# Softmax norms split between GpSimd and VectorE by step, and a head's leaky ReLU as one ScalarE operation

### What does this kernel compute?

```python
def gat_layer(x, graph, W, b):
    h = x @ W
    s = jnp.einsum('bnd,bmd->bnm', h, h) * graph
    s = jnp.where(s == 0.0, NEG_INF, s)
    a = jax.nn.softmax(s, axis=2)
    return jnp.einsum('bnm,bmd->bnd', a, h) + b
heads = jax.vmap(lambda W, b: gat_layer(flow_x, graph, W, b))(Wh, bh)   # 8 heads
cat = jnp.moveaxis(heads, 0, 2).reshape(B, N, H * D)
x = jax.nn.leaky_relu(cat, negative_slope=0.01)
out = gat_layer(x, graph, W_out, b_out)
return jax.nn.leaky_relu(out, negative_slope=0.01)
```

### What does the change do?

VectorE norms step 3 of each unit, with a semaphore of its own, and GpSimd steps 0, 1 and 2. ScalarE makes bias and leaky ReLU with one `Prelu` per head and writes `C32`; before, ScalarE made the small side into `CS` and VectorE took the larger of the two. `CS` and `bhS` are gone. Nearly all slots have new values.

```diff
     "late_rows": 0.1, "left": 1.3, "scores": 3.4, "turn": 7.35, ...        (2.8, 1.7, 4.25, 8.1)
     "times_values": 11.85, "add_h2": 13.55, "head_out": 12.65, ...         (12.3, 14.65, 13.55)
     "exps": 5.85, "rectify": 13.95, ...                                    (5.65, cat_small 13.65, cat 14.45)
     "recip": 6.75, "scale_max": 5.05, "norm_last": 10.1, "low_0": 9.4, ... (6.95, 5.0, none, 9.45)
     "negate": 5.85, "norm": 7.85, "halves_2": 8.0, ...                     (5.5, 7.35, 7.65)
...
             def norm(at, l):
                 r = l % RING
-                wait(pool, "s_rec", at.base + l + 1)
-                for e in (0, 1):
-                    last = pool.tensor_scalar(E[:, r, e, :], E[:, r, e, :], rinv[:, r, e:e + 1], P_SCALE,
-                                              ALU.mult, ALU.mult)
-                last.then_inc(S["s_norm"], 1)
+                if l % NB < NB - 1:
+                    wait(pool, "s_rec", at.base + l + 1)
+                    for e in (0, 1):
+                        last = pool.tensor_scalar(E[:, r, e, :], E[:, r, e, :], rinv[:, r, e:e + 1], P_SCALE,
+                                                  ALU.mult, ALU.mult)
+                    last.then_inc(S["s_norm"], 1)
...
-            def cat_small(at, u):
-                wait_at_ends(act, "c_sb", at.ctwice + 2 * u)
+            def rectify(at, u):
+                wait(act, "h2_ps", at.ubase + u - 1)
                 wait(act, "o_ps", at.ubase + u + 1)
                 for e in (0, 1):
                     h = 2 * (u % 4) + e
-                    act.activation(CS[:, e, :], product_of(u)[e], ACT.Identity, bias=bhS[:, h:h + 1], scale=SLOPE)\
-                        .then_inc(S["c_small"], 1)
+                    act.activation(C32[:, u % 2, e, :], product_of(u)[e], ACT.Prelu, bias=bhP[:, h:h + 1],
+                                   alpha=SLOPE).then_inc(S["c_sb"], 1)
...
+            def norm_last(at, u):
+                l = NB * u + NB - 1
+                r = l % RING
+                wait(dve, "s_rec", at.base + l + 1)
+                for e in (0, 1):
+                    last = dve.tensor_scalar(E[:, r, e, :], E[:, r, e, :], rinv[:, r, e:e + 1], P_SCALE, ALU.mult, ALU.mult)
+                last.then_inc(S["l_norm"], 1)
...
-            def cat(at, u):
-                wait_at_ends(dve, "h2_ps", at.ubase + u - 1)
-                for e in (0, 1):
-                    h = 2 * (u % 4) + e
-                    wait(dve, "c_small", at.ctwice + 2 * u + e + 1)
-                    dve.scalar_tensor_tensor(C32[:, u % 2, e, :], product_of(u)[e], bhP[:, h:h + 1], CS[:, e, :],
-                                             ALU.add, ALU.max).then_inc(S["c_sb"], 1)
```

More of the change, by code:

```diff
@@ L30 @@
 Q_SCALE = 2.0 ** -4
-ARENA = 39424
+ARENA = 38400
 SEMAPHORES = """
@@ L39 @@
     xdh xdl xt_even xt_odd
-    y_ps y_hi y_lo s_ps s_max s_neg s_exp s_rec s_norm t_ps p_low p_high masked
-    av_ps u_hi u_lo o_ps bhs c_small c_sb h2_ps h2_hi h2_sb
+    y_ps y_hi y_lo s_ps s_max s_neg s_exp s_rec s_norm l_norm t_ps p_low p_high masked
+    av_ps u_hi u_lo o_ps bhs c_sb h2_ps h2_hi h2_sb
     pm_rows xv2 xvh xvl no_ps g2 lr r1
@@ L50 @@
 LAG = {
[L52 to L63, removed]
+    "late_rows": 0.1, "left": 1.3, "scores": 3.4, "turn": 7.35, "times_values": 11.85, "add_h2": 13.55,
+    "head_out": 12.65, "rows": 8.85,
+    "later_square": 5.35, "later_root": 6.55, "early_square": 15.35, "early_root": 17.75, "double_high": 0.05, "late_relu": 4.95, "high_0": 8.7, "left_high": 2.4, "exps": 5.85, "probs_low": 8.5, "u_high": 12.85,
+    "rectify": 13.95, "keep_high": 15.55, "rows_sb": 10.55,
+    "later_sum": 4.5, "later_var": 11.35, "later_inverse": 9.35, "early_sum": 13.2, "early_var": 16.65, "early_inverse": 18.3, "low_0": 9.4, "rows_low": 11.75, "left_low": 2.65, "norm_last": 10.1, "recip": 6.75, "scale_max": 5.05, "probs_high": 8.6, "u_low": 13.45,
+    "keep_low": 16.5, "take_out": 14.5, "leaky": 15.65,
+    "columns": 6.7, "send": 15.15,
+    "later_center": 16.45, "later_scale": 19.4, "early_center": 14.3, "early_scale": 20.0, "halves_2": 8.0, "double_low": 1.45, "negate": 5.85, "norm": 7.85, "add_x": 17.35,
 }
@@ L106, in build @@
         bhP = sb("bhP", [P, H], F32)
-        bhS = sb("bhS", [P, H], F32)
         GH = sb("GH", [P, H // 2, P], F16)
@@ L148, in build @@
         UH = part(N, F16).rearrange("p (q n) -> p q n", q=2)
+        first_of_ul = top[0]
         UL = part(N, F16).rearrange("p (q n) -> p q n", q=2)
-        first_of_cs = top[0]
-        CS = part(2 * N).rearrange("p (e n) -> p e n", e=2)
         YH = part(N, F16).rearrange("p (q n) -> p q n", q=2)
@@ L180, in build @@
         stat_0 = at(first_of_xv2, NB * 8 * B).rearrange("p (c i k b) -> p c i k b", c=2, i=NB, k=8)
-        stat = at(first_of_cs, NB * 8 * B).rearrange("p (c i k b) -> p c i k b", c=2, i=NB, k=8)
+        stat = at(first_of_ul, NB * 8 * B).rearrange("p (c i k b) -> p c i k b", c=2, i=NB, k=8)
         PS = ctx.enter_context(nc.psum_tensor("PS", [P, 8, N], F32))
@@ L276, in lefts_before, with wait_for_norm @@
             return math.ceil((l + LAG["turn"] - LAG["left"]) / NB)
+        def wait_for_norm(eng, at, l):
+            u, i = at.ubase + l // NB, l % NB
+            if i < NB - 1:
+                wait(eng, "s_norm", (NB - 1) * u + i + 1)
+            else:
+                wait(eng, "l_norm", u + 1)
         def turned(h):
@@ L497, in halves_2 @@
                     wait(pool, "av_ps", at.ubase + u - 1)
-                    wait(pool, "s_norm", at.base + l + 1)
+                    wait_for_norm(pool, at, l)
                     pool.tensor_copy(P16[:, u % 2, 1, 0], E[:, r]).then_inc(S["b2_hi"], 1)
@@ L641, in _ @@
             act.wait_ge(S["ld_b"], LD_B)
-            act.activation(bhS[:, :], bhT[:, :], ACT.Copy, scale=SLOPE * P_SCALE).then_inc(S["bhs"], 1)
             act.activation(bhP[:, :], bhT[:, :], ACT.Copy, scale=P_SCALE).then_inc(S["bhs"], 1)
-            act.wait_ge(S["bhs"], 2)
+            act.wait_ge(S["bhs"], 1)
             def double_high(at, u):
@@ L672, in high_0 @@
                     wait(act, "av_ps", at.ubase + u - 1)
-                    wait(act, "s_norm", at.base + l + 1)
+                    wait_for_norm(act, at, l)
                     act.activation(P16[:, u % 2, 0, 0], E[:, l % RING], ACT.Copy).then_inc(S["b0_hi"], 1)
@@ L737, in _ @@
                       [(left_high, "left_high"), (u_high, "u_high"),
-                       (cat_small, "cat_small"), (keep_high, "keep_high"), (double_high, "double_high"), (late_relu, "late_relu"),
+                       (rectify, "rectify"), (keep_high, "keep_high"), (double_high, "double_high"), (late_relu, "late_relu"),
                        (later_square, "later_square"), (later_root, "later_root")],
@@ L966, in scale_max @@
                 if l % NB in SENT:
-                    wait_at_ends(dve, "s_norm", at.base + l - RING + 1)
+                    wait_for_norm(dve, at, l - RING)
                     if l % NB == SENT[1]:
@@ L981, in recip @@
                 r = l % RING
-                wait_at_ends(dve, "s_norm", k - RING + 1)
+                wait_for_norm(dve, at, l - RING)
                 wait(dve, "s_exp", k + 1)
@@ L1056, in _ @@
             attention(dve, [(scale_max, "scale_max"), (recip, "recip"), (probs_high, "probs_high"), (low_0, "low_0")],
-                      [(left_low, "left_low"), (u_low, "u_low"), (cat, "cat"),
+                      [(left_low, "left_low"), (norm_last, "norm_last"), (u_low, "u_low"),
                        (keep_low, "keep_low"), (later_sum, "later_sum"), (later_var, "later_var"),
                        (later_inverse, "later_inverse")],
-                      [(left_low, "left_low"), (rows_low, "rows_low"), (take_out, "take_out"), (leaky, "leaky"),
+                      [(left_low, "left_low"), (norm_last, "norm_last"), (rows_low, "rows_low"), (take_out, "take_out"), (leaky, "leaky"),
                        (early_sum, "early_sum"), (early_var, "early_var"), (early_inverse, "early_inverse")])
@@ L1293, in turn @@
                 wait(pe, "p_high", k)
-                wait(pe, "s_norm", at.base + l + 1)
+                wait_for_norm(pe, at, l)
                 pe.nop(nofuse=True)
```

### What did one profiled run look like?

The page is one execution under the profiler, slowest core; times in us unless marked ns, Lnnn a source line. Parts: engine busy times, 40 slices in busy tenths (PEclk is TensorE's granted clock), DMA queues, the critical chain, the costliest instruction groups (busy, mean ns, idle before and its releaser), DMA issues.

```text
span 1169.7 us, 29594 instructions
## 1 busy us (share of the span) xinstructions
PE 1009.2 (86%) x10440; PEld 579.3 (50%) x10440; DVE 955.1 (82%) x2275; ACT 821.6 (70%) x1850; POOL 854.0 (73%) x1238
## 2 busy tenths in 40 slices
PE   5986888889888898998989998898989987679986
PEld 5642455445444454454454454544545555466544
DVE  2564899988889988988989898898989978967665
ACT  4334788878867788888888887887878876632322
POOL 2023888888878788888888888888888889841251
PEclk9998999999989999999999999999999999889998
DMA  8001535554455646545545456565564454300011
GB/s 148 2 1 37 91 74 92 94 89 78 87 80 86 96 77 97 96 89 100 85 92 100 83 95 97 82 101 91 80 109 77 89 86 81 64 11 1 1 28 46
DMA packets 343828, 88.06 MB, mean 75 GB/s; under 512 B 342144, under 2 KB 343168, under 8 KB 343680
## 3 DMA queue, kind: packets, MB, share of 16 engines
q1 hardware_dynamic: 340064, 84.10, 42.4%
q10 hardware_dynamic: 3616, 2.07, 0.9%
HBM read 4.33 MB, written 2.10 MB: 5 GB/s over the span
## 4 chain that ended last, share of the span: by engine, by line
POOL 34%; PE 28%; DVE 13%; issue 12%; ACT 10%; DMA 1%; SPq 1%; DVEq 0%; ACTq 0%; POOLq 0%
POOL arena L489 16%; POOL arena L502 7%; PE PS L1171 7%; ACT arena L665 7%; POOL arena L499 4%; PE PS L1141 4%; POOL negm L483 4%; PE PS L1282 4%; DVE arena L975 3%; PE PS L1319 3%; PE PS L1272 3%; PE PS L1300 2%; DVE arena L1006 2%; PE PS L1328 2%; PE PS L1352 2%
## 5 line engine op out<-in xcount | busy, mean ns | idle before, releaser
L665 ACT ACTIVATE arena<-arena,negm 128x512 f32<-128x512 f32 x576 | 409.7, 714 | 145.2 <-POOL negm L483 144.0
L489 POOL TENSOR_SCALAR arena<-arena,rinv 128x512 f32<-128x512 f32 x576 | 426.5, 740 | 91.0 <-DVE rinv L986 51.6
L975 DVE CUSTOM_DVE_ANT_0 arena<-PS,ADJX 128x512 f32<-128x512 f32 x576 | 372.2, 684 | 6.2 <-PE PS L1282 4.8
L1282 PE MATMUL PS<-arena 64*128 64x512 f16 x1728 | 240.4, 382 | 0.0
L1272 PE MATMUL PS<-MASK,IM 64*128 64x512 bf16 x1152 | 178.3, 385 | 40.9 <-DVE mx L975 40.9
L502 POOL TENSOR_TENSOR arena<-arena 128x512 f16<-128x512 f32 x144 | 166.6, 1178 | 6.2
L1282 PEld LDWEIGHTS PS<-arena 64*128 64x128 f16 x1728 | 91.9, 96 | 99.8 <-issue 6.0
L1300 PEld LDWEIGHTS PS<-ident,arena 64*128 64x128 f32 x2304 | 85.3, 141 | 101.6 <-issue 101.6
L483 POOL TENSOR_SCALAR negm<-mx 128x2 f32<-128x2 f32 x288 | 103.8, 360 | 36.5 <-DVE mx L975 12.1
L1300 PE MATMUL PS<-ident,arena 64*128 64x64 f32 x2304 | 104.3, 231 | 30.1 <-POOL arena L489 28.2
L1319 PE MATMUL PS<-arena,X 128*64 128x256 f32 x1024 | 124.6, 385 | 3.5 <-DVE arena L994 2.7
(11 more groups left out here) (136 smaller groups left out, 1451.5 us busy)
## 6 DMA issues: line engine op xcount, KB each, us to landing
arena<-arena SPq DMA_TRANSPOSE x320, 3.1
X<-in_x_dram SPq DMA_DIRECT2D x16, 128.0 KB, 6.4
out_dram<-X SPq DMA_DIRECT2D x8, 256.0 KB, 2.6
arena<-in_adj_dram ACTq DMA_DIRECT2D x1, 1024.0 KB, 6.1
arena<-in_L_gnn_Wh_dram ACTq DMA_DIRECT2D x2, 256.0 KB, 8.1
arena<-in_L_gnn_W_out_dram ACTq DMA_DIRECT2D x1, 256.0 KB, 9.6
arena<-in_L_gnn_weight_dram ACTq DMA_DIRECT2D x2, 80.0 KB, 6.9
arena<-in_L_gnn_net_params_dram SPq DMA_DIRECT2D x2, 32.0 KB, 6.2
```

Source lines behind the costliest of these rows:

```text
L489: last = pool.tensor_scalar(E[:, r, e, :], E[:, r, e, :], rinv[:, r, e:e + 1], P_SCALE, ALU.mult, ALU.mult)
L665: last = act.activation(E[:, r, e, :], E[:, r, e, :], ACT.Exp, bias=negm[:, r, e:e + 1], accum_out=rsum[:, r, e:e + 1])
L975: dve.tensor_tensor_reduce(out=E[:, r, e, :], in0=scores_of(l)[e], in1=ADJX[:, l % NB, :], scale=1.0, scalar=-3.0e38, op0=ALU.mult, op1=AL ...
L1282: last = pe.matmul(bS[e], left_part[r, u % 2, block], right, start=False, stop=(way == 2), tile_position=(F * e, 0))
```

### How fast was the old version?

| | before |
|---|---|
| median of three runs | 1169.3 us (1166.79 to 1170.76) |
| the profiled execution's own time | 1171.57 us |
| its span in the trace | 1169.7 us |
| TensorE matmul busy, of the span | 1009.2 us (86%) |
| VectorE busy | 955.1 us (82%) |
| GpSimd busy | 854.0 us (73%) |
| ScalarE busy | 821.6 us (70%) |
| mean granted TensorE clock | 0.973 |

### What happened to the run time?

Faster: a run takes 2.5% less time than it did.

| | before | after |
|---|---|---|
| median | 1168.05 us (4 runs) | 1137.2 us (4 runs) |
| ratio after/before | | 0.9745, 95% interval 0.972 to 0.9771 |
| first to last exponential of the attention layer, in the trace | 102.3 to 1019.0 us | 98.5 to 988.1 us |

The kernel is 31 us faster. 27 us of it lie between the attention layer's first and last exponential, 916.7 us apart before and 889.5 us after; the first one starts 3.8 us earlier.

What follows compares the result with a forecast made beforehand. Engines waiting for one another were taken to set the attention stage's period. TensorE's idle time returns 0.4 us per unit, 29 us over 72 units: 1169.3 - 29 = about 1140, with end losses 1143 us, range 1120 to 1168.

Steps and rivals of the forecast that it cites:

- the cause that it gave for the gain: TensorE's idle time behind VectorE, at the scores and `add_h2`, 0.96 us per unit; over a third returns, 0.4 us per unit.
- the size of VectorE's norm: Attention stage: each of two norms VectorE takes over per unit costs 0.35 to 0.4 us, 0.75 us together.
- No engine alone bounds the kernel: Attention stage: engines are 82.7% to 90.6% busy, so their waits for one another set the 12.5 us unit period.
- the largest part of the chain of waits: Attention stage: GpSimd has the largest share of the chain; the change takes 1.45 us of about 11.0 busy per unit.
- The small loss at the ends: A small loss at the ends moves the forecast from about 1140 us to 1143 us.
- The prediction's warning on tables: ScalarE: if `Prelu` and the exponential need different tables, two 1.28 us loads per unit give about 1200 us.

### Why was the prediction right, and where it was not?

The prediction gave 1143 us (1120 to 1168), and 1137.2 us was measured. The time is right. Two of the steps that led to it are not: the cause that it gave for the gain, and the size of VectorE's norm.

**The main cause** is the relief of GpSimd, in a kernel where VectorE was relieved as well. With one Prelu in place of the two operations, and all slots as before, the kernel took 1163.0 us against 1166.7. With the last norm then left out of every engine it took 1119.0 us, 44 us less. With that norm on VectorE it took 1132.8 us, 14 us of that given back. The change itself, with the new slots, took 1137.2 us, so these give nothing and cost about 4 us (5.3 us where they were tried beside the old ones with all norms on GpSimd). From 300 to 900 us the kernels with both parts in old and in new slots have the same 12.0 us per unit; the new slots lose mostly at the layer's start, where the first 16 units, from the first exponential to the 129th, take 204.1 us against 197.0 us. How GpSimd held the others up is seen in ScalarE: in 600 us it waited 89.6 us for negated maxima, which stood in GpSimd's list behind norms and subtractions, and 28.5 us after. That this order of GpSimd's list does the harm, and not its load as such, is argued from the traces; no kernel changed the order alone.

**Neither part works alone.** Moving the norm with VectorE's maximum for the leaky ReLU kept cost 81 us (1248.0 us): VectorE then has 12.3 us of work per unit and the period goes from 12.5 to 13.9 us. 0.4 of these 1.4 us is TensorE taking longer for the same matmuls, at a granted clock of 0.96 against 1.00 between 450 and 750 us. Prelu alone brought 4 us. Together they brought 34 us.

**No engine alone bounds the kernel, the prediction said**, and GpSimd has the largest part of the chain of waits. The second half pointed at the right engine: GpSimd had 34% of the chain, though it was busy for a smaller share than TensorE and VectorE, and after the change it has 9%. But the prediction's sum has no term for GpSimd's relief, and 1.4 us less GpSimd work per unit, at no price to VectorE, moved the time by 44 us.

**The step that failed is the cause of the gain.** The prediction took it from TensorE's idle time behind VectorE, at the scores and at the head's sum, 46.1 us in 600 us, and expected over a third back. In the tally of the changed kernel that is what is seen: the wait at the head's sum is 0.1 us where it was 18.1 us, or 0.38 us per unit, and the wait at the scores is unchanged (28.0 us before, 28.2 after). The period fell by 0.5 us: 0.4 is less idle time of TensorE, and 0.1 is the same matmuls at a slightly higher granted clock (0.99 before, 1.00 after, 300 to 900 us). Yet relief of VectorE did not bring the time down. With Prelu alone VectorE had 9.9 us of work per unit and the wait at the head's sum was gone just the same, but the time fell by 4 us: TensorE's wait for GpSimd's norms at the turns had grown from 4.2 to 17.2 us. Idle time taken away behind one engine came back behind another until GpSimd was relieved too; in the changed kernel the turns wait for GpSimd no longer. That the predicted 0.4 us per unit was met (27 us over the 72 units) is therefore in part luck.

**VectorE's norm was undersized.** The prediction had 0.35 to 0.4 us for one, from a row of 1226 ns for 2048 columns, and 0.75 us per unit. Measured are 824 ns each, 1.6 us per unit. VectorE's busy time per unit therefore fell from 11.2 to 11.1 us and not by 0.75 us. The operation itself, 0.48 us where it met no subtraction, is not far above the estimate; the rest is waiting for GpSimd. Two timelines of the kernel after show it, VectorE's norms (L999, two at a time) and GpSimd (L509 the subtractions, L489 the negation):

```profile
318.84 0.88 DVE L999 TENSOR_SCALAR arena<-arena,rinv 128x512 f32<-128x512 f32 x2
...
655.67 1.40 DVE L999 TENSOR_SCALAR arena<-arena,rinv 128x512 f32<-128x512 f32 x2
```

```profile
319.09 0.31 POOL L489 TENSOR_SCALAR negm<-mx 128x2 f32<-128x2 f32 x1 [1.63 <-DVE mx L981]
...
654.12 2.28 POOL L509 TENSOR_TENSOR arena<-arena 128x512 f16<-128x512 f32 x2
...
656.36 0.40 POOL L489 TENSOR_SCALAR negm<-mx 128x2 f32<-128x2 f32 x1
```

With GpSimd out of its subtraction the pair takes 0.88 us. Begun at 655.67 us, while the subtraction runs to 656.40 us, it takes 1.40 us: 0.73 us until GpSimd is done, and 0.67 us more. Of the 50 pairs between 300 and 900 us, the only two that took less than 0.9 us were the two that met no subtraction. 37 took 1.0 to 1.56 us, and every one of them ended 0.68 us after the subtraction that it had met. The other 11 met two subtractions in a row and took 2.2 to 2.35 us. The Trainium skill, in "SBUF — State Buffer", section "Who interferes with whom", says that VectorE in a 2-port mode and GpSimd take one pair of ports in turn, and that the later one blocks fully. The pairs of this trace agree with that. That a slot clear of the subtraction would save some of the 14 us was not tried.

**The small loss at the ends came.** The prediction took off 3 us for it. The gain of 0.5 us per unit in the middle would be 36 us over 72 units; between the first and the last exponential it is 27 us, since the first 16 units gain only 1.6 us (205.7 us before, 204.1 us after). Another 5 us are gained outside: the first exponential starts 3.8 us earlier, and from the start of the last one to the end it is 149.2 us where it was 150.8 us.

**The prediction's warning on tables did not come true.** It had 1200 us if Prelu and the exponential need different tables. The trace has six table loads before and six after, of 1283 ns each; the two among the layer's units are the switch to a square root and back, before and after alike. Prelu costs 675 ns, as the operation before. The Trainium skill, in "ScalarE activation tables: per-element evaluation and per-set limits", section "What a function is on this engine", says that two functions in one set need no switch, and the count of loads agrees.

**What stays open.** With Prelu kept, 1.3 us per unit of work on VectorE that nothing waits for cost 67 us, where the old maximum cost 115 us in 1.4 us per unit. Neither is load alone, since both stand in VectorE's list ahead of an operation that TensorE waits for. The other 48 us fit the old maximum's place in the head's path. TensorE waited 65.0 us for it in 600 us, and 14 of its 15 stretches at the lower clock level followed a wait there; TensorE's busy time per unit is 11.63 us with the old maximum and 11.27 us with the added work, 0.36 us per unit or, as an estimate, 26 us over 72 units. The rest was not shown by itself, as size and place of the two differ a little. Nor was a kernel run with the last norm left out and the old maximum kept, so it is not known what Prelu is worth when GpSimd's relief costs VectorE nothing.

### What carries over to other kernels?

Where several engines are all 82 to 91% busy, look at which one's in-order list makes short operations wait behind long ones: that engine may set the period though it is not the busiest. Moving work off it needs room on the receiver, so look for two changes that are worth little or less than nothing alone, and try them together on the same slots. A wait of TensorE that a change removes can come back at another place: before counting it as gain, look for what TensorE would wait for next. When VectorE takes over work in SBUF from GpSimd, add GpSimd's running operations to its cost: here the estimate was 0.4 us and the trace had 0.82 us.

### What did the runs show of the hardware?

- VectorE's two norms (SBUF to SBUF, float32, 128x512, scalar from a pointer) take 0.88 us as a pair when GpSimd is out of its subtraction, and end 0.68 us after GpSimd's subtraction when they began during one (37 of 37 pairs).
- It goes the other way too. GpSimd's negation of 128x2 elements has a median of 218 ns between 300 and 900 us in the kernel before, and takes 1064 ns at most. 34 of the 191 took 0.95 us or more; each of these, and no other, started while VectorE subtracted one SBUF tensor from another, and ended 0.07 to 0.08 us after it. One of them:

```profile
611.59 1.54 DVE L955 TENSOR_TENSOR arena<-arena 128x1024 f16<-128x1024 f32 x1
612.15 1.06 POOL L483 TENSOR_SCALAR negm<-mx 128x2 f32<-128x2 f32 x1
```

- The operations of VectorE that read PSUM did not do this: beside them GpSimd's pair of norms takes 1.46 us, as the one from 604.83 us of the trace of before. The 12 of GpSimd's 383 norms that took 1.5 us or more all met VectorE's subtraction of SBUF tensors.
- TensorE's granted clock was 0.96 in a kernel where it waited 65.0 us in 600 us at the head's sum (norm moved, old maximum kept), and four matmuls that take 1.08 us at the higher level took 1.98 us.
- Work on VectorE that nothing waits for cost 67 us in a kernel of 1133 us, at 1.3 us per unit: TensorE's wait for the operation behind it in VectorE's list grew from 8.1 to 49.3 us in 600 us.
